# Moving GpSimd's low weight parts from a segment's head to the end of the segment before, ahead of the context's low part

**Profiler page.** The page is one execution under the profiler, slowest core; times in us unless marked ns, Lnnn a source line. Parts: engine busy times, 40 slices in busy tenths (PEclk is TensorE's granted clock), DMA queues, the critical chain, the costliest instruction groups (busy, mean ns, idle before and its releaser), DMA issues. The chain is left out here.

```text
span 2579.2 us, 37876 instructions
## 1 busy us (share of the span) xinstructions
PE 2509.9 (97%) x13304; PEld 1767.7 (69%) x13304; DVE 2084.0 (81%) x2605; ACT 1245.8 (48%) x1776; POOL 1529.2 (59%) x1150
## 2 busy tenths in 40 slices
PE   8999999999999999999999999999999999998896
PEld 6666566666656578888888866666565666656785
DVE  7888888888888587777777788888888888885696
ACT  5555555555555333333333355545555454543385
POOL 5877877777887521101111077778778777863486
PEclk9999999999999999999999999999999999999998
DMA  4122221212221200000000032121222222125112
GB/s 149 46 58 56 58 50 44 76 46 56 62 50 46 74 21 25 18 24 24 24 24 24 25 82 58 46 72 46 55 67 53 53 50 64 42 52 227 55 51 98
DMA packets 117784, 145.12 MB, mean 56 GB/s; under 512 B 63664, under 2 KB 79024, under 8 KB 116624
## 3 DMA queue, kind: packets, MB, share of 16 engines
q1 hardware_dynamic: 115776, 138.22, 20.0%
q0 software_dynamic: 1872, 5.12, 0.6%
HBM read 80.94 MB, written 11.82 MB: 36 GB/s over the span
## 5 line engine op out<-in xcount | busy, mean ns | idle before, releaser
L331 POOL TENSOR_TENSOR L0a_psums<-L0a_psums,L0a_probs 128x512 f32<-128x512 f32 x384 | 478.8, 1289 | 0.0
L331 POOL TENSOR_TENSOR L1a_psums<-L1a_psums,L1a_probs 128x512 f32<-128x512 f32 x384 | 478.8, 1286 | 0.0
L535 DVE TENSOR_REDUCE L1a_row_max<-psum 128x2 f32<-128x2048 f32 x128 | 293.5, 2293 | 57.8 <-PE psum L801 57.8
L535 DVE TENSOR_REDUCE L0a_row_max<-psum 128x2 f32<-128x2048 f32 x128 | 293.5, 2293 | 57.7 <-PE psum L801 57.6
L405 ACT ACTIVATE L0a_probs<-psum 128x1024 f32<-128x1024 f32 x256 | 251.5, 1026 | 106.0 <-PE psum L824 105.8
L405 ACT ACTIVATE L1a_probs<-psum 128x1024 f32<-128x1024 f32 x256 | 251.5, 1026 | 105.1 <-PE psum L824 105.0
L1214 DVE SCALAR_TENSOR_TENSOR xres<-psum,L0e_weights_of,xres 128x256 f32<-128x256 f32 x544 | 225.7, 477 | 24.3 <-PE psum L1426 23.2
L838 PE MATMUL psum<-L0a_probs,L0a_v 128*64 128x512 f32 x1024 | 240.4, 601 | 0.0
L838 PE MATMUL psum<-L1a_probs,L1a_v 128*64 128x512 f32 x1024 | 240.4, 601 | 0.0
L1412 PE MATMUL psum<-xnT_hi,L0e_w_hi 128*128 128x512 f32 x544 | 214.0, 393 | 0.3 <-DVE L0e_hid L1225 0.3
L1412 PE MATMUL psum<-xnT_lo,L0e_w_hi 128*128 128x512 f32 x544 | 213.5, 392 | 0.0
(11 more groups left out here) (390 smaller groups left out, 6120.3 us busy)
## 6 DMA issues: line engine op xcount, KB each, us to landing
L0a_k_hs<-L0a_k_st SPq DMA_DIRECT2D x64, 256.0 KB, 3.6
L1a_k_hs<-L1a_k_st SPq DMA_DIRECT2D x64, 256.0 KB, 3.6
L0a_raw<-in_attention SPq DMA_DIRECT2D x33, 384.0 KB, 3.4
L1a_raw<-in_attention SPq DMA_DIRECT2D x33, 384.0 KB, 3.4
L1weights<-in_sorted SPq DMA_DIRECT2D x2, 6144.0 KB, 23.2
L0a_q_hh<-L0a_q_hh SPq DMA_DIRECT2D x64, 128.0 KB, 2.3
L1a_q_hh<-L1a_q_hh SPq DMA_DIRECT2D x64, 128.0 KB, 2.3
ctx_stage<-in_experts SPq DMA_DIRECT2D x19, 384.0 KB, 3.0
```

The costliest lines, as they stand in the source:

```text
L331: nc.gpsimd.tensor_tensor(psums[:, h, :], a, probs[:, h, kv, :], ALU.add).then_inc(sem["acc"], 1)
L535: nc.vector.reduce_max(row_max[:, qt, 0:33:32], psum[:, 0:4 * BANK].rearrange("p (h k) -> p h k", h=2), axis=AX.X).then_inc(sem["max"], 1)
```

**Timings so far.**

| what | before |
|---|---|
| time, median of 3 runs | 2584.11 us (2584.03 to 2584.72) |
| profiled execution, its own time | 2581.48 us |
| its span | 2579.2 us |
| TensorE (PE) busy | 2509.9 us, 97% |
| VectorE (DVE) busy | 2084.0 us, 81% |
| GpSimd (POOL) busy | 1529.2 us, 59% |
| ScalarE (ACT) busy | 1245.8 us, 48% |
| TensorE's waits for the split output (L553), L0a | 3.2 us in 5 waits |
| the same, L1a | 2.7 us in 4 waits, the longest 1.1 us |

**Reference program.**

```python
def attention(x, context, w_q, w_k, w_v, w_o, b_o):   # 4 batches, 512 rows of 256; context 1024 rows of 192
    q = (x @ w_q).reshape(B, Sq, 16, 64).transpose(0, 2, 1, 3)
    k = (context @ w_k).reshape(B, Skv, 16, 64).transpose(0, 2, 1, 3)
    v = (context @ w_v).reshape(B, Skv, 16, 64).transpose(0, 2, 1, 3)
    attn = softmax(einsum('bhid,bhjd->bhij', q, k) * 64 ** -0.5)
    out = einsum('bhij,bhjd->bhid', attn, v).transpose(0, 2, 1, 3).reshape(B, Sq, 1024)
    return out @ w_o + b_o

x = x + attention(layernorm(x), ctx, ...); x = x + experts0(layernorm(x))
x = x + attention(layernorm(x), ctx, ...); x = x + experts1(layernorm(x))
```

**Change tried.** The low parts that segment i+1 made at its head are made by segment i behind its adds, and, in segments that prepare a context, ahead of the context's low part. The first segment's are made before the loop. The operations and their number stay the same. Where a segment prepares no context, the order of GpSimd's operations is the one of before. A wait of GpSimd for its own low weights stands ahead of the context's low part.

```diff
-                        def segment(i):
+                        def low_parts(i):
+
                             if i % 2 == 0 and i // 2 + 1 < PAIRS:
                                 low_values(i // 2 + 1)
                             if i + 3 < WEIGHTS:
                                 low_weights(i + 3)
+
+                        def segment(i):
                             n = 0
...
                                     n += 1
+                            if i + 1 < SEGMENTS:
+                                low_parts(i + 1)
                             n = prepares(i)
                             if n is not None:
...
                                 pool.wait_ge(sem["acc"], ACCS * (i + 1))
+                                if i + 1 < SEGMENTS and i + 4 < WEIGHTS:
+                                    pool.wait_ge(sem["wlo"], i + 5)
                                 pool.wait_ge(sem["chi"], n + 1)
...
                         low_weights(2)
+                        low_parts(0)
                         for i in range(SEGMENTS):
                             segment(i)
```

**Effect.** About level: a run takes 0.31% less time than it did.

| | before | after |
|---|---|---|
| median | 2584.22 us (6 runs, 2580.63 to 2585.46) | 2574.57 us (6 runs, 2572.42 to 2578.02) |
| profiled execution, its own time | 2581.48 us | 2578.02 us |
| its span | 2579.2 us | 2575.9 us |

The ratio is 0.9969, 95% interval 0.9959 to 0.9979: faster, by 9.65 us between the medians, and by over 0.2% in the whole interval. The two traces differ by 3.3 us of span only, as the profiled execution after was the slowest of its six, so the trace has to be read by stretches.

What follows compares the result with a forecast made beforehand. The prediction took TensorE to set the pace in the attention phases, with GpSimd mostly idle. It summed 2584.1 - 7 x 0.76 = 2578.8 us, range 2577.8 to 2582.0.

Steps and rivals of the forecast that it cites:

- the change gains only in seven segments of the attention phases: Order changes only around a batch's first two segments, in batches preparing a context: four in L0a, three in L1a; gain 5.3 us.
- each loses 0.76 us: Segment around the second reordered place: 27.00 us between last row maxima against 26.24 before it, TensorE's restart included.
- GpSimd's block of low parts would end about 1.0 us earlier: No longer beginning behind the 1.04 us context cast, GpSimd's block would end at some 723.9 us instead of 724.87.
- the sum would still stall about 0.5 us: VectorE's first statistics sum, four columns, waiting for GpSimd's SBUF access, would stall about 0.5 us instead of 1.4.
- The split output: Output behind the sum would come about 0.9 us earlier, so TensorE's wait of about 0.5 us per batch should vanish.
- weights loaded earlier might delay the small copies of row maxima: Slower case: loads released some 3 us earlier cost 1 us in each of 14 segments, 2592.8 us; slower: 0.03.
- the base from which the gain was subtracted: Whole kernel's time before the change, taken as 2584.1 us, from which 7 x 0.76 us was subtracted.

**Why the prediction was wrong in its time, and what was right in its mechanism.**

The main cause of the gain, for 5.5 of the 9.65 us, is that VectorE's first statistics sum of a batch no longer waits long for GpSimd. This sum stands at the head of the third segment of a batch (a segment is the work on one pair of heads). It adds two inputs of four or eight columns from SBUF; before the change it took 1.47 us, up to the end of GpSimd's low part of the weights, and 0.17 where GpSimd was idle. Seven segments were 0.8 us longer for it. With the change the sum takes 0.53 us (median), and the two attention phases take 817.1 us each instead of 820.3 and 819.5: 5.5 us less. That this is the stall, and not the earlier weights, shows in the kernel before with GpSimd told to wait for the sums: its weights' low parts came about 1.4 us later than before, its sums took 0.17 us, and its phases took the same 817.2 us.

This agrees with the Trainium skill, SBUF — State Buffer, section "Who interferes with whom": a VectorE instruction with two SBUF inputs contends with a GpSimd instruction that reads SBUF, and the one that comes second is blocked until the first is done. The traces agree: before the change the sum began at 723.42 us, inside GpSimd's operation of 723.03 to 724.87, and ended at 724.89; after it, it ended 0.03 us behind another operation of GpSimd, the context's low part (724.22 and 724.19).

Point by point:

- That the change gains only in seven segments of the attention phases, that each loses 0.76 us, TensorE's restart after its wait included, and that all of it comes back: right. It was 0.79 in the mean of the seven, 5.5 us against the 5.3 forecast.
- That GpSimd's block of low parts would end about 1.0 us earlier, and the sum would still stall about 0.5 us: right. Counted from the start of VectorE's last row maximum of the segment ahead, the block ended 0.93 us earlier (5.20 us after it before the change, 4.27 with it), and the sum took 0.55 us, of which some 0.4 is stall. The split output, which TensorE had waited for by some 0.5 us, moved 0.92 us ahead, and so the rest of the stall costs nothing.
- That weights loaded earlier might delay the small copies of row maxima that TensorE's score products need: it did not happen. No segment became longer than its counterpart before the change by more than 0.02 us.
- The step that failed is the base from which the gain was subtracted, 2584.1 us, and with it the width of the range. The base was the median of three executions within 0.7 us of each other, and the range began 1.0 us below the forecast of 2578.8. The page before already had the counter-evidence, a profiled execution of 2581.48 us, 2.6 less. In the later comparisons the unchanged kernel ran from 2578.80 to 2585.58 us, with medians of 2582.41, 2582.63 and 2582.78 and a mean of 2582.5 over 52 executions, so the base was some 1.6 us too high; the changed one ran from 2571.84 to 2579.84, with a median of 2574.43. From 2582.5 the same subtraction gives 2577.2, already below the range. The other 2.6 us down to the measured 2574.57 were in no term of the sum either, and their cause is only known in part.

So of the 9.65 us between the first medians, 5.5 are shown, and a part is luck of the draw: the six executions of the kernel before in that comparison averaged 2583.9 us, 1.4 above the 52 later ones. With the comparison repeated the ratio was 0.9974 (0.9965 to 0.9984), which holds the 0.9979 that 5.5 us would be; with TensorE's gaps in the start (the 30 us or so ahead of the first segment) filled by throwaway transposes in both kernels they differed by 5.7 us in the means and 6.4 in the medians. Unfilled executions with the same granted clock of TensorE over the whole program differ by 6.0 to 6.7 us in the means (at 0.990 2584.2 against 2578.0, the latter a single one, at 0.991 2583.1 against 2577.1, at 0.992 2581.0 against 2574.3). What is left beyond 5.5 us has no place in the traces that belongs to the change. Whether the changed kernel gets the full clock a little more often than the one before (0.9917 in the mean of 15 executions, against 0.9912 of the 52), which would be a further gain of its own, stays open.

The clock of the start depends on how TensorE was kept busy just before. In the first trace of the changed kernel TensorE idled 1.72 us ahead of its first transposes of x and 1.71 for the context's low part; then its products ran at half clock (0.50, the 1.2 GHz level), 0.63 us each instead of 0.40. In the second trace of the same kernel these waits were 0.94 and 1.08 us, and the clock stayed at 1.00. One wait alone does not decide it: a later one of 1.59 us stands in both traces, and only in the first did half clock follow it. The first key products of the first trace, then of the second (start in us, us, engine, line and operation, [idle before, and what ended it]):

```profile
13.30 0.76 PE L721 MATMUL psum<-ctx_hi,L0a_w_split 128*128 128x512 f32 x1 [1.71 <-DVE ctx_hl L627]
13.86 0.63 PE L721 MATMUL psum<-ctx_lo,L0a_w_split 128*128 128x512 f32 x1
```

```profile
12.32 0.48 PE L721 MATMUL psum<-ctx_hi,L0a_w_split 128*128 128x512 f32 x1 [1.08 <-DVE ctx_hl L627]
12.64 0.39 PE L721 MATMUL psum<-ctx_lo,L0a_w_split 128*128 128x512 f32 x1
```

The Trainium skill, TensorE: Matmul & The Clock Gate, section "HAM oscillation — how this bites in real kernels", tells of a matmul kernel in which TensorE's waits for loads throttled its clock again before the next products. The traces agree in kind, at the waits given here: with the gaps filled, the clock was 1.00 for the first 40 us in both kernels, and the start took 29.5 us in both.

**What to carry to other kernels.**

Where GpSimd and VectorE both work on SBUF, look at VectorE's smallest instructions with two SBUF inputs: one of four columns that took 1.47 us instead of 0.17 was waiting, though the profile lists no idle time for it. Here it was mended alike by letting GpSimd finish earlier and by holding GpSimd back until the sums were done. Price such a place by the period of the segment beside an undisturbed one (27.00 against 26.24 us), and count its occurrences. And take a gain of 0.2% from stretches of the traces rather than from the medians of few executions: here the phases repeat within 0.1 us, while whole executions scatter by 7 to 8 us.

**What the runs showed that was not expected.**

The start of the changed kernel, with the same instructions in the same order, took 28.6 us in one execution and 33.6 in another. About 1.0 of these 5.0 us is another stall between VectorE and GpSimd, decided by a race. VectorE's pair of operations that normalizes two tiles of x and GpSimd's low part of the context start at nearly the same time (first and second trace of the changed kernel):

```profile
9.19 1.69 DVE L688 TENSOR_SCALAR L0a_probs<-xres,L0a_rstd,L0a_shift 128x256 f32<-128x256 f32 x2 [0.15 <-DVE L0a_shift L611]
9.42 1.30 POOL L360 TENSOR_TENSOR ctx_lo<-ctx_stage,ctx_hi 128x512 fp32r<-128x512 f32 x1 [7.78 <-ACT ctx_hl L448]
```

```profile
9.17 0.74 DVE L688 TENSOR_SCALAR L0a_probs<-xres,L0a_rstd,L0a_shift 128x256 f32<-128x256 f32 x2 [0.15 <-DVE L0a_shift L611]
9.57 2.06 POOL L360 TENSOR_TENSOR ctx_lo<-ctx_stage,ctx_hi 128x512 fp32r<-128x512 f32 x1 [7.93 <-ACT ctx_hl L448]
```

Where GpSimd began 0.23 us after the pair, the pair took 1.69 us; where it began 0.40 us after, the pair took 0.74, GpSimd's operation 2.06 instead of 1.30, and TensorE's first key product came 0.98 us earlier (12.32 instead of 13.30). In the other five traces GpSimd began 0.21 to 0.24 us after the pair, and the pair took 1.69 us. With the gaps filled it took 1.69 too, at the full clock, and the start took 29.5 us: 0.9 above 28.6. The other 4 us of the difference lie behind that product, where the trace of 33.6 us has its two stretches at half clock.

A quicker opening went with a slower start. TensorE opens with 40 transposes that nobody reads; in the five unfilled traces they took 7.49, 7.14, 6.82, 6.56 and 6.41 us, TensorE's wait behind them was 0.94, 1.25, 1.53, 1.72 and 1.91 us, the clock of the first 40 us was 1.00, 0.96, 0.96, 0.87 and 0.87, and the starts took 28.6, 31.0, 30.8, 33.6 and 33.5 us. This is an order seen in five traces, with near ties; no run shows by itself that the wait is the cause.

The stretch between the attention phases, which the change does not touch, took 645.0 to 647.4 us; why is not known.
